# Fewer single rows on ScalarE, one SyncE row set from the first superblock on, and row numbers loaded per superblock

### What does this kernel compute?

```python
def _egnn_conv(x, src, dst, edge_attr, W_msg, W_edge, W_root, b):
    msg = x[src] @ W_msg + edge_attr @ W_edge
    agg = jax.ops.segment_max(msg, dst, num_segments=x.shape[0])
    agg = jnp.where(jnp.isneginf(agg), 0.0, agg)
    return agg + x @ W_root + b

h = jnp.maximum(_layernorm(x, axis=-1), 0.0)
c1 = leaky_relu(_egnn_conv(h,  src, dst, edge_attr, W1_msg, W1_edge, W1_root, b1))
c2 = leaky_relu(_egnn_conv(c1, src, dst, edge_attr, W2_msg, W2_edge, W2_root, b2))
return x + c2
```

### What was edited?

ScalarE makes three single tiles per superblock, in blocks 9, 16 and 22, where it made four, in blocks 8, 13, 18 and 22. SyncE's tile in block 22 is now made by single rows in superblock 0 of each layer too, where it was gathered there. The row numbers are no longer loaded once for all superblocks: each single has a buffer for one superblock, which the engine that makes the single reloads after it has read the last chunk. A chunk has 8 row numbers where it had 16.

```diff
--- before.py
+++ after.py
@@ -26,11 +26,10 @@
 BY_SP, BY_ACT = "sp", "act"
 
 SINGLES = (
-    Single(BY_ACT, 8, 3, (1, 1)),
-    Single(BY_ACT, 13, 3, (1, 1)),
-    Single(BY_ACT, 18, 3, (1, 1)),
+    Single(BY_ACT, 9, 3, (1, 1)),
+    Single(BY_ACT, 16, 3, (1, 1)),
     Single(BY_ACT, 22, 3, (1, 1)),
-    Single(BY_SP, 22, 2, (1, 1)),
+    Single(BY_SP, 22, 2, (0, 0)),
 )
 
 
@@ -59,7 +58,7 @@
 
 
 ROW_SLOTS = 6
-CHUNK = 16
+CHUNK = 8
 ROUNDS_OF = (rounds_of(0, ((0, 1, 2), (1, SUPERS // 2, 2), (SUPERS // 2, SUPERS // 2 + 1, 1), (SUPERS // 2 + 1, SUPERS, 0))),
              rounds_of(1, ((0, 1, 0), (1, SUPERS, 0))))
 EPS = 1e-5
@@ -155,7 +154,7 @@
         ea_sb = [sb(f"ea_sb{r}", [P, GROUPS[0], P], F32) for r in range(3)]
         rows = [sb(f"rows{s}", [P, TPB, D], F32) for s in range(ROW_SLOTS)]
         single = [sb(f"single{q}", [P, D] if s.by == BY_SP else [D, P], F32) for q, s in enumerate(SINGLES)]
-        single_idx = sb("single_idx", [len(SINGLES), SUPERS * P], I32)
+        single_idx = [sb(f"single_idx{q}", [1, P], I32) for q in range(len(SINGLES))]
         run_rows = [sb(f"run_rows{r}", [P, GROUPS[0] * TPB, D], F32) for r in range(3)]
         hot_p = [sb(f"hot_p{b}", [P, TPB, P], BF16) for b in range(2)]
         hot_c = [sb(f"hot_c{b}", [P, TPB, NCOL], BF16) for b in range(2)]
@@ -203,7 +202,7 @@
         s_const = sem("constants_made")
         s_mask = sem("mask_steps")
         s_junk = sem("junk_rows_cleared")
-        s_single_idx = sem("single_idx_loaded")
+        s_single_idx = [sem(f"single_idx_loaded{q}") for q in range(len(SINGLES))]
         s_root_stored = [sem(f"root_stored{s}") for s in range(2)]
         s_root_loaded = [sem(f"root_loaded{s}") for s in range(2)]
         s_fix = sem("fix_steps")
@@ -365,17 +364,33 @@
             mine = [q for q, s in enumerate(SINGLES) if s.by == who]
             held = [eng.alloc_register(f"{who}_row{k}_{r}") for r in range(CHUNK)]
 
+            def load_idx(u, q):
+                eng.dma_start(single_idx[q][:], src_single[bass.ds(u, 1), q]).then_inc(s_single_idx[q], 16)
+
+            def load_first_idx():
+                for q in mine:
+                    load_idx(SINGLES[q].first[0], q)
+
+            def last_idx_loaded():
+                for q in mine:
+                    eng.wait_ge(s_single_idx[q], (2 * SUPERS - sum(SINGLES[q].first) + 1) * 16)
+
             def part(u, g, w):
                 chunks = [(q, c) for q in mine if q in w.active for c in range(0, P, CHUNK)]
                 for q, c in chunks[len(chunks) * g // NG:len(chunks) * (g + 1) // NG]:
+                    first = SINGLES[q].first
                     if c == 0:
+                        eng.wait_ge(s_single_idx[q], (u + (1 - first[0] + k * (SUPERS - first[1]))) * 16)
+                        eng.nop(nofuse=True)
                         wait(eng, m.messages, (u - 1) * SB + SINGLES[q].block + 1)
                         eng.nop(nofuse=True)
-                    eng.load(held, single_idx[q:q + 1, bass.ds(u * P + c, CHUNK)])
+                    eng.load(held, single_idx[q][:, c:c + CHUNK])
                     for r in range(CHUNK):
                         node = eng.snap(held[r], min_val=0, max_val=NBLK * BLOCK - 1)
                         place(q, c + r, node)
-            return part
+                    if c + CHUNK == P:
+                        load_idx(u + 1, q)
+            return part, load_first_idx, last_idx_loaded
 
         BLOCKS_OF = [cdiv(NBLK, 2), NBLK // 2]
 
@@ -430,7 +445,7 @@
                 def place_row(q, e, node):
                     sp.dma_start(single[q][e:e + 1, :], y_table[bass.ds(node, 1), :]).then_inc(m.single_made[q], 16)
 
-                rows_part = one_by_one(sp, BY_SP, k, place_row)
+                rows_part, load_first_idx, last_idx_loaded = one_by_one(sp, BY_SP, k, place_row)
 
                 def load_group(u, g):
                     r, n = g % 3, GROUPS[g]
@@ -449,6 +464,8 @@
                     if at_start and g == 0:
                         for h in range(3):
                             load_group(0, h)
+                        if k == 0:
+                            load_first_idx()
                         wait_y_stored(sp, k)
                     elif not at_start or g >= 3:
 
@@ -459,10 +476,8 @@
                         for b in blocks_of(g):
                             for a in y_blocks_at(b):
                                 load_y(a)
-                        if g == NG - 1:
-                            sp.wait_ge(s_single_idx, 16)
                     rows_part(u, g, w)
-                return step
+                return step, last_idx_loaded
 
             def store_out(a, s, u):
                 wait(sp, s_fin, a + 1)
@@ -471,12 +486,11 @@
 
             over_node_pairs(sp, load_x)
             sp.dma_start(dst_seq[:], dst_run).then_inc(s_dst_runs, 16)
-            sp.dma_start(single_idx[:], src_single).then_inc(s_single_idx, 16)
             sp.wait_ge(s_const, CLEARED)
             load_edge_weights(0)
             sp.wait_ge(s_iota, POOL_CONSTANTS)
             sp.dma_start(run_table[JUNK:JUNK + P], ones[:, 0:D]).then_inc(s_junk, 16)
-            over_edges(sp, 0, load_edges(0))
+            over_edges(sp, 0, load_edges(0)[0])
             load_node_weights(sp, 1)
             load_edge_weights(1)
 
@@ -485,7 +499,9 @@
                 store_root(a, s, u)
 
             over_nodes(sp, store_node_rows)
-            over_edges(sp, 1, load_edges(1))
+            step, last_idx_loaded = load_edges(1)
+            over_edges(sp, 1, step)
+            last_idx_loaded()
             for s in range(2):
                 sp.wait_ge(s_root_stored[s], 16 * BLOCKS_OF[s])
             for a in range(2):
@@ -817,7 +833,7 @@
                     if e == P - 1:
                         ins.then_inc(m.single_made[q], 1)
 
-                columns_part = one_by_one(act, BY_ACT, k, place_column)
+                columns_part, load_first_idx, last_idx_loaded = one_by_one(act, BY_ACT, k, place_column)
 
                 def copy_y_t(a):
                     act.wait_ge(m.y_turned, a + 1)
@@ -836,7 +852,7 @@
                 def step(u, g, w):
                     if isinstance(u, int) and u == 0:
                         if k == 0 and g == 0:
-                            act.wait_ge(s_single_idx, 16)
+                            load_first_idx()
                             act.wait_ge(s_split, SPLIT_STEPS)
                         for b in blocks_of(g):
                             for a in y_blocks_at(b):
@@ -848,12 +864,14 @@
                         store(u, g - 1)
                     elif not (isinstance(u, int) and u == 0):
                         store(u - 1, NG - 1)
-                return step, store
+                return step, store, last_idx_loaded
 
             def store_all_runs(k):
-                step, store = store_runs(k)
+                step, store, last_idx_loaded = store_runs(k)
                 over_edges(act, k, step)
                 store(SUPERS - 1, NG - 1)
+                if k == 1:
+                    last_idx_loaded()
 
             load_node_weights(act, 0)
             act.wait_ge(s_iota, POOL_CONSTANTS)
@@ -1134,7 +1152,7 @@
     src_flat = np.zeros(P * steps, src.dtype)
     src_flat[:E] = src
     src_tiles = src_flat.reshape(P, SUPERS, TILES).transpose(1, 0, 2)
-    src_single = np.stack([src_tiles[:, :, s.block * TPB + s.tile].reshape(-1) for s in SINGLES])
+    src_single = np.stack([src_tiles[[*range(SUPERS), s.first[1]], :, s.block * TPB + s.tile] for s in SINGLES], axis=1)
     dst_run = np.full(P * steps + 2, N, dst.dtype)
     dst_run[0] = -1
     dst_run[1:E + 1] = dst
```

### What does the profiler show before the change?

The page is one execution under the profiler, slowest core; times in us unless marked ns, Lnnn a source line. Parts: engine busy times, 40 slices in busy tenths (PEclk is TensorE's granted clock), DMA queues, the critical chain, the costliest instruction groups (busy, mean ns, idle before and its releaser), DMA issues. The chain is left out here.

```text
span 4087.3 us, 82505 instructions
## 1 busy us (share of the span) xinstructions
PE 2265.9 (55%) x6122; PEld 1110.6 (27%) x6122; DVE 1585.5 (39%) x4251; ACT 1981.2 (48%) x16588; POOL 3023.1 (74%) x3193
## 2 busy tenths in 40 slices
PE   6656666566555555555755555555555555455530
PEld 5333333333222222222632222222222222222210
DVE  6677777775422222222522222222222222222224
ACT  3255555555555555554323555555555555555520
POOL 4777777777777777776767777777777777777766
PEclk7886777776675575565876756656756655765655
DMA  4433333333333333333334333333333333333333
GB/s 144 122 99 101 99 96 101 101 94 97 101 91 100 94 97 98 94 99 89 108 109 121 98 98 93 101 98 93 100 101 93 101 101 92 99 100 93 99 91 105
DMA packets 227882, 409.70 MB, mean 100 GB/s; under 512 B 98650, under 2 KB 128527, under 8 KB 227279
## 3 DMA queue, kind: packets, MB, share of 16 engines
q0 software_dynamic: 101504, 156.11, 18.0%
q10 hardware_dynamic: 33010, 158.75, 9.9%
q1 hardware_dynamic: 92770, 89.84, 7.7%
HBM read 230.99 MB, written 173.44 MB: 99 GB/s over the span
## 5 line engine op out<-in xcount | busy, mean ns | idle before, releaser
L509 POOL DMA_INDIRECT rows<-y_table,idx x2968 | 2803.3, 945 | 928.9 <-issue 885.3
L816 ACT ACTIVATE single<-wide 96x1 f32 x16384 | 1847.5, 199 | 1606.9 <-issue 1333.7
L665 PE MATMUL pair_a<-rows,ident 128*128 128x384 f32 (+1 forms) x1496 | 1019.3, 778 | 1532.6 <-DMA rows<-y_table,idx 1531.8
L958 DVE SCALAR_TENSOR_TENSOR run_rows<-run_rows,mask,pair_a 128x96 f32<-128x96 f32 x2992 | 937.5, 313 | 2246.7 <-PE pair_a L665 1799.3
L683 PE MATMUL pair_a<-w_edge,ea_sb 128*128 128x384 f32 x1496 | 982.4, 754 | 9.2 <-DMA ea_sb<-edge_attr_t 5.0
L665 PEld LDWEIGHTS pair_a<-rows,ident 128*128 128x128 f32 x1496 | 326.0, 268 | 2253.5 <-DMA rows<-y_table,idx 2240.3
L683 PEld LDWEIGHTS pair_a<-w_edge,ea_sb 128*128 128x128 f32 x1496 | 401.9, 290 | 240.8 <-issue 210.7
L936 DVE TENSOR_TENSOR hot_p<-ps_iota,dst_p 128x512 bf16<-128x512 f32 x391 | 267.7, 685 | 19.8 <-issue 19.6
L509 POOL DMA_INDIRECT agg<-run_table,end_row x200 | 196.7, 984 | 63.3 <-issue 60.3
L936 DVE TENSOR_TENSOR hot_c<-ps_iota,dst_c 128x400 bf16<-128x400 f32 x391 | 220.2, 563 | 0.0
L704 PE MATMUL ps_count<-hot_c,hot_p 128*128 128x100 bf16 x1564 | 150.1, 248 | 49.2 <-DVE hot_c L936 48.3
(11 more groups left out here) (114 smaller groups left out, 675.6 us busy)
## 6 DMA issues: line engine op xcount, KB each, us to landing
run_table<-run_rows ACTq DMA_DIRECT2D x170, 768.0 KB
single<-y_table SPq DMA_DIRECT2D x4096, 0.4 KB
rows<-y_table,idx POOLq DMA_INDIRECT x2968
ea_sb<-edge_attr_t SPq DMA_DIRECT2D x170, 256.0 KB
run_table<-run_rows ACTq DMA_DIRECT2D x34, 576.0 KB
agg<-y_table SPq DMA_DIRECT2D x50, 192.0 KB, 2.5
ea_sb<-edge_attr_t SPq DMA_DIRECT2D x34, 192.0 KB
y_table<-y_sb SPq DMA_DIRECT2D x25, 192.0 KB, 1.9
```

The source lines that it names most:

```text
L509: return pool.indirect_dma_start(out=dst, out_offset=None, in_=table, in_offset=bass.IndirectOffsetOnAxis(ap=index, axis=0))
L665: mm = pe.matmul(out[:, t * D:(t + n) * D], ident[:], rows[s][:, t:t + n, :].rearrange("p t d -> p (t d)"), start=False, stop=t == runs[-1 ...
L816: ins = act.activation(single[q][:, e:e + 1], y_t[:, bass.ds(node, 1)], ACT.Copy)
L958: dve.scalar_tensor_tensor(out=run_rows[r][:, slot, :], in0=last, scalar=mask[:, bass.ds(n * TPB + j, 1)], in1=ps_msg[msg_bank(b)][:, j * ...
```

### How fast was the old version?

| what | value |
|---|---|
| median of 3 runs | 4087.06 us (4082.51 to 4089.16) |
| the profiled execution: its own time | 4089.16 us |
| its span in the profile | 4087.3 us |
| POOL busy | 3023.1 us (74%) |
| PE busy (TensorE matmul) | 2265.9 us (55%) |
| ACT busy (ScalarE) | 1981.2 us (48%) |
| DVE busy (VectorE) | 1585.5 us (39%) |
| mean granted TensorE clock | 0.662 |

### What was expected?

The prediction took POOL's gathers to bound the edge stages. It summed 4087 + 37 (more gathers) + 84 (POOL's stalls for indices) = 4208 us, range 4140 to 4270.

### Did it help?

The edit cost 2.8% of the run time.

| | before | after |
|---|---|---|
| median | 4086.39 us (4 runs, 4082.51 to 4089.16) | 4198.85 us (4 runs, 4194.3 to 4205.7) |
| after / before | | 1.0277, 95% interval 1.0259 to 1.0295 |
| span of the profiled execution | 4087.3 us | 4195.7 us |
| POOL busy | 3023.1 us | 3057.5 us |
| ACT busy | 1981.2 us | 1591.8 us |

The change costs 112 us, 2.8%. It was forecast at 4208 us, so the direction and the size came out. POOL busy is GpSimd's busy time, ACT busy ScalarE's.

A forecast was written before the change was run, and what follows sets the result against it.

The forecast's parts named there:

- The gathers: Edge stages of both layers: 30 more POOL gathers at 1.24 us each, 37 us, all on the path.
- The alternative: Edge stages: lighter ScalarE copying takes 40 ns off each of 2998 gathers, no SyncE stalls, near 4004 us; faster 0.04.
- The waits: Superblock 0 of each layer: SyncE's rows ahead of index loads stall POOL 42 us per layer, 84 in both.
- The length of a chunk: SyncE's single rows: a chunk boundary costs about 2.2 us, a chunk of 8 about 5.3, 11 to 16 per group.
- The spare time: Superblock 0: group 3's indices have some 4 us spare before POOL wants them, superblock 1's have nothing spare.
- ScalarE would stay just level with POOL: ScalarE saves a quarter of 1847 us of copies but has 48 register loads for 32; no cost or gain.

### Why was the prediction right, and what in it was mis-sized?

**The main cause.** A layer goes through 17 superblocks of edges, each in six groups, and a single is a tile of 128 rows that ScalarE copies column by column, or that SyncE fetches with one DMA a row, in place of one gather by POOL. The changed kernel is 112 us (2.8%) slower. About 38 us of it are 30 more gathers on POOL, whose gathers follow each other with hardly a wait for another engine in the edge stages, and about 74 us are waits of POOL for indices that SyncE issues behind single rows in superblock 0 of each layer. Each part was put in alone: three ScalarE singles for four in the kernel before, which is 32 gathers more, gave +40.7 us (ratio 1.0097); SyncE's single from superblock 0 on, which is two gathers fewer and the waits, gave +73.6 us (ratio 1.0176).

**The gathers: right.** The step was that each tile taken from ScalarE is one more gather on the critical engine, 30 more in all at 1.24 us, 37 us. The changed kernel has 2998 gathers for 2968, 1.25 us from one to the next where none waits. The alternative, that lighter copying on ScalarE would make the gathers faster, did not show: 945 ns each before, 947 after, and both values appeared in two kernels with the same reduced copying (947 with one ScalarE single fewer as the only change, 945 in the changed kernel with SyncE's rows from superblock 1 on).

**The waits: right in place, 84 us forecast, 74 measured.** The step was that in superblock 0 SyncE issues the indices only about 4 us before POOL wants them, or with nothing spare at superblock 1, so that rows put in front of them stall POOL. Forecast were 12, 6, 11 and 13 us per layer. The trace shows 12.4, 5.1, 10.3 and 12.4 us in layer 1 and 11.0, 4.2, 9.4 and 11.8 us in layer 2. With the index loads of groups 3 to 5 moved ahead of the same rows, and the rows kept, the waits before these groups were gone (one of 0.84 us was left) and the kernel took 4151.54 us, 1.0168 times the kernel before, where the changed kernel has 1.0277; only the wait before superblock 1, whose load stayed behind the rows, was left. So it is SyncE's order and not the 256 added transfers.

The Trainium skill, "DMA: Bandwidth & Descriptors", section "Issuing engines are not separate DMA queues", says that starting DMAs from several engines saves only the sequencer's time to start them, "which is usually small relative to the DMA itself". No run here moved rows from one issuing engine to another, but the trace shows the time itself: 16 rows of 0.4 KB took SyncE 6.61 us to issue, 0.41 us each. One such issue is small beside the 2.4 us from the issue of an index load to POOL's next gather, as the page has it; 24 of them in a row with their row numbers took 12.0 to 13.0 us, and this sum held the indices back.

**The length of a chunk: mis-sized.** The step was that a boundary between chunks of 16 costs 2.2 us, so a chunk of 8 takes 5.3 us and the rows of a group 11 to 16 us. The 2.2 us were all that 32 rows take more than twice 16 (15.51 us against 2 x 6.61), and they hold single slow rows too: two of those 32 came 0.76 and 0.89 us after the row before. From the last row of a chunk of 16 to the first of the next it is 1.70 us in the median, 1.3 more than the 0.42 from row to row, and in the changed kernel's chunks of 8 it is 1.22 us, 0.8 more. From the end of the table loads to the end of the rows, 16 rows took 8.4 us and 24 took 12.9 to 14.0, 4.2 to 4.7 us a chunk. The rows ahead of the eight loads, 22 chunks in all, took 97.6 us together, where 5.3 us a chunk would be 117.

**The spare time: mis-sized too, and luck.** The forecast took 33 of its 117 us off as hidden, 4 to 5 us before groups 3, 4 and 5 and 3 us before superblock 1, where its own reading was that nothing was spare. Hidden were 23 us: 1.6 to 4.5 us before the three groups, 0.9 and 1.4 us before superblock 1. One reason is that the rows of groups 0 to 2 also delay the loads of the table, which the forecast left out: the last table load of group 2 was done 1.6 us later in layer 1, and 0.6 in layer 2, against POOL's first gather than before. Too much for the rows and too much for what hides them partly cancelled, and so the waits came out within 10 us.

**ScalarE: wrong, and harmless.** The step was that ScalarE would stay just level with POOL, because 48 register loads for 32 would eat what the fourth single gave back. They did not. ScalarE's timeline, of the kernel before and then of the changed one (in brackets its idle time before):

```profile
1507.11 1.78 ACT L816 ACTIVATE single<-wide 96x1 f32 x16 [1.04 <-issue]
1509.92 1.78 ACT L816 ACTIVATE single<-wide 96x1 f32 x16 [1.04 <-issue]
```

```profile
1517.26 0.94 ACT L832 ACTIVATE single<-wide 96x1 f32 x8 [0.48 <-issue]
1518.68 0.94 ACT L832 ACTIVATE single<-wide 96x1 f32 x8 [0.48 <-issue]
...
1613.85 0.94 ACT L832 ACTIVATE single<-wide 96x1 f32 x8 [0.47 <-issue]
1621.54 0.35 ACTq L848 DMA_DIRECT2D run_table<-run_rows  x1
```

A chunk of 16 took 2.81 us from start to start, two chunks of 8 take 2 x 1.42 = 2.84. So a single costs ScalarE the same, about 23 us, and one fewer per superblock is slack: the last two lines show it done at 1614.8 and waiting until 1621.5 us to store. None of this slack could shorten the kernel, since POOL sets the time. Nor do the smaller chunks and the reloads lengthen it: the changed kernel with SyncE's rows again only from superblock 1 took 4120.29 us, against 4122.38 us with ScalarE's singles cut alone.

**Luck in the sum.** The forecast of 4208 us was 9 above the measured 4198.85: the waits came out 10 us smaller than forecast. Two terms that were not in the sum cancelled between the two profiled executions, an earlier first gather of layer 1 (-6.4 us) and gathers 2 ns slower (+6.8 us). Neither belongs to the change: with the index loads moved ahead, a kernel that is the same up to its first gather had that gather at 66.06 us (67.34 before, 60.98 in the changed kernel) and took 945 ns a gather, and the kernel before with only ScalarE's singles cut had 59.88 us and 947 ns. What makes them stays open.

### What carries over to other kernels?

Look for the engine that has no idle time but its own issue. Work handed back to it costs its full price (here 1.25 us a gather), and slack gained on another engine was worth nothing. When commands are added to an engine that also issues loads for the critical one, find the commands behind them in program order and how early their data arrive today: extra issue time in front of them is hidden only up to that margin. Work that isn't urgent goes behind the urgent load of the next stage.

### What did the runs show of the hardware that was not expected?

The idle time of ScalarE at a chunk boundary was lower where it read fewer row numbers: 1.04 us before a chunk of 16, 0.48 us before one of 8. SyncE shows the same: from the last row of a chunk to the first of the next it took 1.70 us in the median with chunks of 16 and 1.22 us with chunks of 8, against 0.42 us from row to row inside a chunk. The address of the load is computed from the superblock in the first case and fixed in the second, and no run took the two apart.
